# Gathered whole-array products in one attention stage, ternary weights made once, an earlier softmax and a store by batch

## The edit

Splat's fills are moved to two slots of each twelve (every sixth slot), several to a slot, with an order among those of one slot, and the value product of a unit is made in one piece. In all strip stages the first, opening products of the shifted scores come ahead of the slot's scores, the layernorm's statistics and rows are spread one to a slot, and the row reciprocals get a second buffer. Feed-forward weights are loaded and made ternary once, at the start of the first stage. In the experts stage, masking and exponential of the second softmax come earlier on VectorE and ScalarE, and TensorE makes shared pair 9 and the third shared output ahead of its transposes. The last experts stage stores each batch when it is complete, in place of one store after all.

```diff
 def build_big_attention(...):
+            for tile, source in zip((ffn_w[:, :, :], c.ffn_bias[:, :], ffn_affine[:, :, :]), ffn_dram):
+                sp.dma_start(tile, source).then_inc(ffn_loaded.sem, 16)
...
             def start():                               # TensorE
                 transpose_x(0, (TB, OTB))
+                ffn_mean()
...
                 project(0, 2)
+                ffn_shift()
...
             def start():                               # VectorE
                 norm.moments(dve, 0)
                 norm.rows(dve, 0)
+                sum_weights()
                 scale_bias(0, 0, 0)
+                make_ternary()
                 copy_v(0, 0)
+                shift_bias()
...
 def build_strips(c, kind, ins):
-    V_LAG = LANES + E_LAG + (2 if selected else 1)
-    V_GAP = 1
-    ROWS_LAG = V_LAG + V_GAP + 2
-    OUT_LAG = ROWS_LAG + {"rope": 2, "splat": 3, "differential": 16}[kind]
+    gathered = kind == "splat"
+    V_LAG = LANES + E_LAG + (4 if gathered else 2 if selected else 1)
+    V_GAP = 0 if gathered else 1
+    ROWS_LAG = V_LAG + (LANES if gathered else V_GAP + 2)
+    OUT_LAG = ROWS_LAG + {"rope": 2, "splat": 6, "differential": 16}[kind]
...
-    MOMENTS, NORMED, FIRST_T, PROJECT = {"rope": (-44, -42, -38, -34), "differential": (-60, -57, -52, -48),
-                                         "splat": (-90, -87, -82, -78)}[kind]
-    FED_MOMENTS, FED_NORMED, FED_T, FED_Y = (MOMENTS - at for at in ((19, 16, 11, 7) if kind == "splat" else (18, 15, 10, 6)))
+    MOMENTS, FIRST_T = {"rope": (-50, -38), "differential": (-66, -52), "splat": (-73, -62)}[kind]
+    FED_MOMENTS, FED_T, FED_Y = (MOMENTS - at for at in ((19, 7, 1) if gathered else (18, 8, 4)))
+    NORMED, FED_NORMED = MOMENTS + 2 * NT + 2, FED_MOMENTS + 2 * NT + 2
+    MADE = {"rope": -34, "differential": -48, "splat": -56}[kind]
-    ARGUED, BENT = -62, -40
+    ARGUED, BENT = -36, -24
...
+        step = 0 if gathered else 1
         if fed:
-            plan += [(start + FED_T + k, "fT", b, k) for k in range(KD)]
-            plan += [(start + FED_Y + 2 * half, "fy", b, half) for half in range(2)]
+            plan += [(start + FED_T + step * k, "fT", b, k) for k in range(KD)]
+            plan += [(start + FED_Y + 2 * step * half, "fy", b, half) for half in range(2)]
...
             for part in wide(n):
-                plan.append((at, what, b, part))
-                at += 2
+                plan.append((at + 2 * step * part, what, b, part))
+            at += LANES // 2 if gathered else 2 * len(wide(n))
         for g in range(NG):
             first = start + g * span
-            plan += [(first - 3 - 2 * (len(strips) - i), f"{what} strip", b, g) for i, what in enumerate(strips)]
+            for i, what in enumerate(strips):
+                before = 8 - 6 * i if gathered else 3 + 2 * (len(strips) - i)
+                plan.append((first - before, f"{what} strip", b, g))
...
+        order = ("values", "rows", f"{topped} top strip", "q strip", "k strip", "k2 strip")
+    plan.sort(key=lambda f: (f[0], rank(f[1])))
...
-            if fed:
-                for n in ("ffn_w", "ffn_bias", "ffn_affine"):
-                    after(pe, ffn_loaded[n], 16)
-                make_ffn_weights()
             for slot in range(first_slot, last_slot + 1):
+                if 0 <= slot - E_LAG < lanes:
+                    open_shifted(slot - E_LAG)
                 if 0 <= slot < lanes:
                     scores(slot)
                 if 0 <= slot - E_LAG < lanes:
                     shifted_scores(slot - E_LAG)
                 u, at = divmod(slot - V_LAG, LANES)
-                if at == 0 and 0 <= u < units:
+                if not gathered and at == 0 and 0 <= u < units:
...
 def build_moe(c, ins, out_dram=None):
+            if out_dram is not None:
+                for b in range(B):
+                    after(sp, sig["y_added"], units - B + b + 1)
+                    sp.dma_start(out_dram[b].rearrange("(t p) d -> p t d", p=P),
+                                 c.x_cols(b, 0, TURN).rearrange("p (t d) -> p t d", t=NT)).then_inc(stored.sem, 16)
...
             shared_pair(7)                             # TensorE
             shared_pair(8)
+            shared_pair(9)
+            shared_output(2)
             after(pe, once["soft_ready"], 1)
             transpose_entries(soft, once["softT_filled"], once["softT_ready"])
-            shared_pair(9)
-            shared_output(2)
...
             silu_pair(7)                               # ScalarE
-            silu_pair(8)
             after(act, once["arg_ready"], 2)
             nc.scalar.activation(dense[:, :, :], dense[:, :, :], ACT.Exp).then_inc(once["exp_done"].sem, 1)
+            silu_pair(8)
+            silu_pair(9)
             copy_entries(softT, once["softT_filled"], once["softT_ready"])
...
             add_shared(1)                              # VectorE
+            mask_entries()
             multiply_pair(7)
             shares()
+            soften()
             multiply_pair(8)
-            soften()
             multiply_pair(9)
```

More of the change, by code:

```diff
@@ L120, in __init__ @@
         self.eye = sb("strip_eye", [P, P // NT], BF16)
+        self.ffn_scaled = sb("ffn_scaled", [P, KD, D])
+        self.ffn_bias = sb("ffn_bias", [1, 2 * D])
         self.masks_made = False
@@ L198, in __init__, with stats, variance @@
         self.xT_ready = c.counter("xT_ready", KD)
-    def moments(self, dve, turn, batch=None, twice=False):
+    def stats(self, dve, turn, batch, t):
+        nc = self.c.nc
+        nc.vector.bn_stats(self.c.stats[:, t, :], self.c.x_cols(batch, t * D, D)).then_inc(self.stats_done.sem, 1)
+    def variance(self, dve, turn, twice=False):
         c, nc = self.c, self.c.nc
-        batch = turn if batch is None else batch
-        for t in range(NT):
-            nc.vector.bn_stats(c.stats[:, t, :], c.x_cols(batch, t * D, D)).then_inc(self.stats_done.sem, 1)
         dve.wait_ge(self.stats_done.sem, self.stats_done.at(turn, NT))
@@ L212, in moments, with row, rows @@
         nc.vector.tensor_scalar(c.var_eps[:, :], c.mean_var[:, :, 1], grow, floor, ALU.mult, ALU.add).then_inc(self.var_ready.sem, 1)
-    def rows(self, dve, turn, batch=None):
-        c, nc = self.c, self.c.nc
-        batch = turn if batch is None else batch
-        dve.wait_ge(self.rstd_ready.sem, self.rstd_ready.at(turn, 1))
+    def moments(self, dve, turn):
+        for t in range(NT):
+            self.stats(dve, turn, turn, t)
+        self.variance(dve, turn)
+    def row(self, dve, turn, batch, t):
+        c, nc = self.c, self.c.nc
+        if t == 0:
+            dve.wait_ge(self.rstd_ready.sem, self.rstd_ready.at(turn, 1))
+        nc.vector.tensor_scalar(c.xn[:, t, :], c.x_cols(batch, t * D, D), c.mean_var[:, t, 0:1], c.rstd[:, t:t + 1],
+                                ALU.subtract, ALU.mult).then_inc(self.xn_ready.sem, 1)
+    def rows(self, dve, turn):
         for t in range(NT):
-            nc.vector.tensor_scalar(c.xn[:, t, :], c.x_cols(batch, t * D, D), c.mean_var[:, t, 0:1], c.rstd[:, t:t + 1],
-                                    ALU.subtract, ALU.mult).then_inc(self.xn_ready.sem, 1)
+            self.row(dve, turn, turn, t)
     def pool(self, pool, turn):
@@ L341, in build_big_attention @@
     y_added = c.counter("big_y_added", 1, credit=1)
+    ffn_loaded = c.counter("ffn_loaded", 48)
+    abs_done = c.counter("ffn_abs_done", 1)
+    mean_filled = c.counter("ffn_mean_filled", 1)
+    ternary_ready = c.counter("ffn_ternary_ready", 1)
+    shift_filled = c.counter("ffn_shift_filled", 1)
+    ffn_chain = Chain(c, "ffn_chain")
     QV, K, S0, TB, OTB, Y0 = 0, 1, 2, 4, 5, 6
     with ExitStack() as ctx:
+        ffn_w = c.sb("ffn_w", [P, KD, D], ctx=ctx)
+        ffn_affine = c.sb("ffn_affine", [P, 2, KD], ctx=ctx)
+        ffn_limit = c.sb("ffn_limit", [P, 3], ctx=ctx)
         w = c.sb("big_w", [P, 2, PACK0], ctx=ctx)
@@ L453, in transpose_x, with ffn_mean, ffn_shift @@
                 norm.tensor(pe, banks)
+            def ffn_mean():
+                pe.wait_ge(abs_done.sem, abs_done.at(0, 1))
+                nc.tensor.matmul(c.bank[:, S0, 0:1], c.all_ones[:, :], ffn_limit[:, 0:1], start=True, stop=True)\
+                  .then_inc(mean_filled.sem, 1)
+            def ffn_shift():
+                pe.wait_ge(ternary_ready.sem, ternary_ready.at(0, 1))
+                for k in range(KD):
+                    last = nc.tensor.matmul(c.bank[0:1, TB, 0:D], ffn_affine[:, 1, k:k + 1], ffn_w[:, k, :],
+                                            start=(k == 0), stop=(k == KD - 1))
+                last.then_inc(shift_filled.sem, 1)
             def start():
                 transpose_x(0, (TB, OTB))
+                ffn_mean()
                 pe.wait_ge(norm.xT_ready.sem, norm.xT_ready.at(0, KD))
@@ L594, in copy_pT, with sum_weights, make_ternary, shift_bias @@
                   .then_inc(pt_ready.sem, 1)
+            def sum_weights():
```

(130 more changed lines are left out.)

45 lines of the change are left out of this document (15 added, 30 removed).

## What the kernel has to compute

```python
x = x + big_attention(layernorm(x))          # 16 heads of 128
x = x + ffn(layernorm(x))                    # ternary weights: clip(round(w / mean|w|), -1, 1)
x = x + differential_attention(layernorm(x)) # two softmax maps per head
x = x + ffn(layernorm(x))                    # the same weights again
x = x + splat_attention(layernorm(x))
x = x + moe(layernorm(x))
x = x + rope_attention(layernorm(x))
x = x + moe(layernorm(x))

# splat attention: two softmaxes per head of 16 columns, blended
scores = q @ k.T / 4
std = softmax(causal(scores)) @ v
gsa = softmax(causal(scores + 0.3 * splat_attn)) @ v   # splat_attn from exp and tanh features of q and k
out = ((1 - blend) * std + blend * gsa) @ Wo

# moe: routing, then a second softmax within each of 8 experts' 8 entries
flat = keep_top6(softmax(x @ gate_weight.T))[:, inv_mapping]
soft = softmax(where(flat == 0, -1e9, flat), axis=-1)
y = sum over experts of expert(x, soft) * flat.sum(-1)
y = y + silu(x @ sh_gate.T) * (x @ sh_up.T) @ sh_down.T
```

## Baseline

| what | value |
|---|---|
| median of the timed runs | 3630.47 us |
| profiled execution, its own time | 3637.93 us |
| its span | 3636.3 us |
| granted TensorE clock, mean | 0.955 |
| TensorE (PE) busy | 3445.1 us, 95% |
| VectorE (DVE) busy | 1742.8 us, 48% |
| ScalarE (ACT) busy | 1105.8 us, 30% |
| GpSimd (POOL) busy | 418.2 us, 11% |
| store of the result, 2048 KB, issue to landing | 7.5 us |

### Profiler output for the unedited kernel

One profiled execution on the slowest core, in us unless ns is written; L12 is line 12 of the kernel. 1 busy time (PEld: TensorE's weight loads), 2 busy tenths in 40 slices (PEclk: granted clock), 3 DMA queues, 4 the chain that ended last, 5 costly groups with the idle time before them and its releaser, 6 DMA issues. The chain is left out here.

```text
span 3636.3 us, 51293 instructions
## 1 busy us (share of the span) xinstructions
PE 3445.1 (95%) x19198; PEld 2023.2 (56%) x19198; DVE 1742.8 (48%) x6264; ACT 1105.8 (30%) x2251; POOL 418.2 (11%) x569
## 2 busy tenths in 40 slices
PE   8999999997999998799999979999989998899998
PEld 5666666664555554555565554444446665444444
DVE  4455554554566563455655453333346554333333
ACT  2333333331355453244545521000004453100000
POOL 0000000001133243022231210000000000000000
PEclk9999999997799998799999989999999998999999
DMA  2111111110000000000000011222100001122111
GB/s 68 51 39 52 46 42 49 46 46 20 1 1 1 1 1 18 7 1 1 2 1 1 1 56 18 46 33 47 18 16 1 1 2 57 13 33 47 32 32 32
DMA packets 32835, 89.13 MB, mean 25 GB/s; under 512 B 6004, under 2 KB 9716, under 8 KB 30328
## 3 DMA queue, kind: packets, MB, share of 16 engines
q1 hardware_dynamic: 29160, 76.38, 9.2%
q0 software_dynamic: 3472, 9.97, 0.9%
HBM read 67.33 MB, written 2.10 MB: 19 GB/s over the span
## 5 line engine op out<-in xcount | busy, mean ns | idle before, releaser
L2149 DVE CUSTOM_DVE_ANT_0 splat_added<-bank,strip_mask 128x384 f32<-128x384 f32 (+3 forms) x512 | 227.4, 488 | 189.2 <-PE bank L1795 188.5
L2149 DVE CUSTOM_DVE_ANT_0 differential_added<-bank,strip_mask 128x384 f32<-128x384 f32 (+3 forms) x512 | 229.6, 488 | 154.2 <-PE bank L1795 150.6
L1795 PE MATMUL bank<-differential_k_strip,differential_q_strip 32*128 32x512 f32 (+3 forms) x1024 | 265.3, 495 | 5.6 <-DVE differential_q_rows L2149 4.6
L592 DVE COPY big_pT<-bank 128x128 f32<-128x128 f32 (+3 forms) x256 | 125.4, 490 | 300.1 <-PE bank L423 300.1
L1823 PE MATMUL bank<-differential_top_strip,differential_k_strip 32*128 32x512 f32 (+3 forms) x1024 | 262.6, 476 | 1.4 <-ACT differential_pT L1907 1.4
L2699 ACT ACTIVATE moe_silu<-bank 128x512 f32<-128x512 f32 x64 | 38.3, 598 | 738.9 <-PE bank L2594 738.9
L529 ACT ACTIVATE big_probs<-big_masked,big_neg_max 128x128 f32<-128x128 f32 (+3 forms) x256 | 142.7, 558 | 355.3 <-DVE big_neg_max L579 355.3
L1907 ACT ACTIVATE splat_pT<-bank 128x512 f32<-128x512 f32 (+1 forms) x384 | 188.3, 525 | 199.7 <-PE bank L1823 198.4
L1907 ACT ACTIVATE differential_pT<-bank 128x512 f32<-128x512 f32 (+1 forms) x384 | 186.7, 525 | 202.3 <-PE bank L1823 201.8
L402 PE MATMUL bank<-x_normed_T,big_w 128*128 128x512 f32 x512 | 244.1, 600 | 0.8 <-ACT x_normed_T L241 0.7
L2587 PE MATMUL bank<-moe_xeT,moe_w 128*128 128x512 f32 x512 | 236.8, 605 | 0.0
(11 more groups left out here) (389 smaller groups left out, 6760.3 us busy)
## 6 DMA issues: line engine op xcount, KB each, us to landing
big_w<-in_big_w SPq DMA_DIRECT2D x64, 449.0 KB, 3.2
moe_w<-in_moe_w SPq DMA_DIRECT2D x16, 1248.0 KB, 5.6
moe_rep<-moe_softT SPq DMA_DIRECT2D x128, 128.0 KB
big_wo<-in_big_wo POOLq DMA_DIRECT2D x64, 128.0 KB, 2.3
moe_sw<-in_moe_shared SPq DMA_DIRECT2D x2, 1088.0 KB, 5.3
out<-x_resid SPq DMA_DIRECT2D x1, 2048.0 KB, 7.5
x_resid<-in_x POOLq DMA_DIRECT2D x1, 1536.0 KB, 7.7
x_resid<-in_x SPq DMA_DIRECT2D x1, 512.0 KB, 3.9
```

What stands on the lines that cost most here:

```text
L592: nc.vector.tensor_copy(pT[:, slot, 0:i + 1, i * P:(i + 1) * P], c.bank[:, TB, 0:(i + 1) * P].rearrange("p (j q) -> p j q", q=P))\
L1795: last = nc.tensor.matmul(bank[:, at:at + (i + 1) * P], queries[rows, i * P:(i + 1) * P], keys[rows, 0:(i + 1) * P], start=True, stop=True)
L2149: last = nc.vector.tensor_tensor_reduce(scratch, bank[:, at:at + width], mask[:, T - width:T], 1.0, -3e38, ALU.add, ALU.max, top)
```

## Measured

The kernel now needs 1.0% less time.

The changed kernel takes 3591.37 us (median of 4 runs, 3585.45 to 3596.26) where the kernel before takes 3628.62 us beside it; the ratio is 0.9896, with a 95% interval of 0.9876 to 0.9917. So the change saves 37 us of the forecast 62, and the time lies inside the forecast range. The traces show single executions; the one of the kernel before, at 3637.93 us, took longer than any of its timed runs, so the stages of the two traces differ by 50 us in all and not by 37.

The account below looks back on a forecast made before the run. The prediction took the kernel to be bound by TensorE, busy for 95% of the span; its terms, 30 + 16 - 3 + 15 + 4 = 62 us, gave 3568 us, between 3520 and 3608.

Parts of the forecast that it names:

- gathering: Splat: whole-array products put into two slots of every twelve end fewer overlaps of strip products; at most about 50 us, net 30.
- the softmax: Experts: a shared pair and an output ahead of TensorE's wait for moe_soft (16.1 us, twice 8.1) cover it; 15 us.
- the prologues: Differential's and splat's starts: ternary-weight waits go, half of that was cover, and the second batch's feed leaves splat's; 16 us.
- the store: End of the kernel: the last store shrinks from 2048 KB to 512 KB after the end; 4 us.
- third and fourth products that wait for a bank to drain: Splat's gathered slots: further products in one slot must wait for a bank to drain; 20 us taken back.
- the lanes' engines run dry: Splat: gathered products wait 2 us in each of 64 slots, about 130 us lost, near 3676 us; chance of slower 0.04.
- the same work in the first stage: First stage's start: the ternary weights are made there instead; 3 us taken off the prologues' 16.
- cover for the normalization: Prologues: half of the waits for ternary weights (9.5, 5.1 us and a like one in splat) hid normalization, which stays.

## Afterwards

### Why the prediction was right about gathering and the softmax, and counted too much in the sum

The prediction forecast 62 us less: 30 from gathering, 13 from the prologues and ternary weights, 15 from the earlier softmax, 4 from the store. Measured were 37 us less. Gathering, the softmax and the store gained what was forecast or more. The sum came out smaller for two reasons: the prologues brought next to nothing of their 13, and one step that was given no price, the opening products of the shifted scores ahead of the slot's scores, cost time through the granted clock of TensorE (20 us when added alone to the kernel before). Time at the full clock, called clocked time, is mean span times mean granted clock over the timed runs, and the rest of the span is the loss to the low clock: 54 us of clocked time went and 15 us of loss came. That the total stayed in the range is in part luck, since the 14 to 16 us that gathering and the softmax brought beyond their forecast covered the prologues' shortfall.

**The main cause of the gain is gathering.** With splat's whole-array products spread over the slots again, each unit's value product in two pieces as before, and all else kept, the kernel took 3635.5 us against 3593.05 for the changed kernel on the same chip: the gain of the whole change is gone. The prediction read this rightly from the kernel before, where one slot between two whole-array products took 1.25 us and two slots took 1.27 us: products on different groups of 32 rows overlap, and each whole-array product ends that. The same 4340 products of splat take 572.0 us gathered and 612.7 us spread. The Trainium skill, on the page TensorEngine Tiling (Array Packing), section Key Properties, says that a change of the tiling mode drains the array; the trace agrees in so far as fewer changes cost 40.7 us less, though no row shows a drain by itself.

The size was off. The prediction allowed at most 50 us, though its own figures (290 us of slots less 227.4 us of VectorE's maxima) leave 63, and took 20 back for third and fourth products that wait for a bank to drain. In the changed kernel's splat stage, the waits of whole-array products for a drained bank come to some 4 us:

```profile
PE bank L1753 <- ACT splat_plain_strip L1947: 1.7, 2, 0.8
...
PE bank L1753 <- ACT splat_top_strip L1940: 0.7, 3, 0.2
PE bank L1747 <- DVE splat_second L2194: 0.6, 2, 0.3
PE bank L1767 <- DVE splat_second L2194: 0.6, 2, 0.3
PE bank L1753 <- DVE splat_attn L2194: 0.6, 2, 0.3
```

Those are waits of TensorE between 1575 and 2050 us: total, times, longest. In clocked time gathering is worth 40 us (3459 against 3419), not 30. The fear that the lanes' engines run dry behind the gathered products did not come true.

**The softmax** of the experts was forecast at 15 us, twice TensorE's wait of 8.1 less a little. With its order put back alone the kernel took 3612.06 us, 19 us more: the wait came back (14.9 us in all), and the loss to the low clock rose by about 9 us beside 9 us of clocked time. **The store** of each batch by itself was forecast at 4 us: from the last output product to the end of the span it was 9.9 us before and is 5.0 now.

**The prologues were the step that failed.** For the stretches of differential and splat ahead of their first strip product the prediction counted 16 us, less 3 for the same work in the first stage, which grew by only 0.6 in the traces. It took half of the waits for the ternary weights to be cover for the normalization, and half to be gain. In differential, waits of 12.3 us for the weights went, and a wait of 11.3 us for the normalized rows stands in their place; the first strip product comes 3.4 us earlier in its stage. Even that is no more than traces of the same code differ by: the prologue before took 48.9 us in one and 44.4 us in another. The reason stands in the timelines. In the kernel before, VectorE normalized the rows only 3 us ahead of the end of TensorE's last wait for the weights:

```profile
858.83 1.38 DVE L219 TENSOR_SCALAR x_normed<-x_resid,mean_var,rstd 128x256 f32<-128x256 f32 x4 [4.88 <-POOL rstd L225]
...
861.88 1.87 PE L1682 MATMUL bank<-differential_ffn_w,differential_ffn_affine 128*1 128x256 f32 x4 [7.22 <-DVEq L2021]
```

In the changed kernel the chain to the rows is as long as it was:

```profile
853.10 0.40 DVE L215 TENSOR_SCALAR var_eps<-mean_var 128x4 f32<-128x4 f32 x1
853.42 3.64 POOL L2296 MEMSET differential_k_rows<- 128x4224 f32 x1
...
858.36 1.04 POOL L236 TENSOR_TENSOR rstd<-var_eps,minus_half 128x4 f32<-128x4 f32 x1
```

The variance is ready at 853.5 us, but its reciprocal root is GpSimd's, which is still filling the stage's tiles until 858.4 us. The same wait for GpSimd stands in the kernel before. So nearly all of TensorE's wait was cover, not half.

In splat the prologue became 10 to 11 us shorter, but no run shows that the weights had a part in it. With the next batch's feed-forward and the layernorm behind it (its feed) put back into it, the prologue took 75.3 us, where the kernel before has 71.6. TensorE's waits in it, before and then with the feed put back:

```profile
PE bank L1678 <- DVE splat_ffn_limit L2010: 4.5, 1, 4.5
PE bank L1701 <- DVE x_normed L219: 4.1, 2, 2.5
PE bank L1682 <- DVEq L2021: 2.3, 1, 2.3
```

```profile
PE bank L1753 <- DVE x_normed L226: 10.9, 3, 6.0
```

The 6.8 us of waits for the weights became 6.8 us more for the normalized rows. What shortened the prologue is that the feed left it, and that work only moved behind the first strip product. Of the 54 us of clocked time that went, gathering accounts for 40, the softmax for 9 and the store for 5, so within a few us nothing is left for the prologues. Without the feed, moreover, the low clock lasts longer in the trace. Ten-microsecond windows of the changed kernel (its second trace), from 30 us after splat's first strip product on:

```profile
1541.80:1551.80 10.00, 9.91 (x25) 5.24 (x23) 2.38 (x7) 0.00 (x0) 0.00 (x0) 0.61 0.01 2
1551.80:1561.80 10.00, 8.94 (x41) 5.61 (x41) 8.30 (x40) 1.78 (x3) 1.01 (x1) 0.56 0.00 0
1561.80:1571.80 10.00, 10.00 (x61) 7.71 (x55) 4.49 (x17) 5.29 (x10) 1.27 (x2) 0.59 0.00 0
```

and of the kernel with only that feed put back into the prologue, likewise from 30 us on:

```profile
1555.20:1565.20 10.00, 10.00 (x61) 7.69 (x61) 5.28 (x26) 3.65 (x7) 0.64 (x1) 0.50 0.00 0
1565.20:1575.20 10.00, 10.00 (x73) 7.32 (x71) 4.58 (x19) 6.74 (x13) 0.86 (x2) 0.93 0.01 2
1575.20:1585.20 10.00, 9.88 (x89) 6.83 (x89) 2.53 (x16) 5.16 (x10) 1.63 (x3) 1.00 0.00 1
```

The granted clock moves between its two levels of 1.2 and 2.4 GHz, 0.5 and 1.0 in these rows. With the feed back, it is at 0.93 forty microseconds after the first strip product; without it, it is still at 0.59 fifty microseconds after. That kernel took 3583.47 us, 0.9878 times the kernel before on its chip (0.9854 to 0.9902), against 0.9894 (0.9875 to 0.9914) for the changed one. So moving the feed out of the prologue saved nothing that the times show, where the prediction booked it as a saving; that it cost time is not shown, as the intervals overlap. Whether the sooner clock comes from the whole-array work at that place or from the stage's later start is not settled by one trace.

**The step that was left out** is that the opening products of the shifted scores come ahead of the slot's scores. The prediction did not price it. Added alone to the kernel before, this order made it 20 us slower (3647.86 us, ratio 1.0055, 1.0038 to 1.0072). Taken alone out of the changed kernel, it left a ratio of 0.9866 (0.9834 to 0.9898) against 0.9894, a gain of about 10 us that is not clear of the noise. It takes no array time: in the kernel before the clocked time stays at 3476 us, and the loss rises from 150 to 170. The cost is in the granted clock, in the traces above all in differential, where the function that holds the opening products makes none. But that function also holds the wait for ScalarE to free a bank, and this wait now stands ahead of the scores. The page's row of weight loads for differential's scores shows what ends their idle time. In the kernel before, and in it with the opening products ahead:

```profile
L1795 PEld LDWEIGHTS bank<-differential_k_strip,differential_q_strip 32*128 32x128 f32 x1024 | 125.3, 197 | 105.0 <-DVE differential_q_rows L2149 59.2
```

```profile
L1795 PEld LDWEIGHTS bank<-differential_k_strip,differential_q_strip 32*128 32x128 f32 x1024 | 133.8, 198 | 107.6 <-ACT differential_pT L1913 53.1
```

The idle time is nearly the same, its end has passed from VectorE's maxima to ScalarE's exponentials. With the same 3808 products, differential took 548.9 us at a clock of 0.92 before the step and 563.3 us at 0.90 with it; in the changed kernel it took 554.7 us, and 545.3 us once the step was taken out. These are single traces, and the step is not all that sets this time: the changed kernel with only splat's products spread has the same differential, with the moved wait and the same end of the idle time, and took 549.4 us. That stage began at 891.6 us where the changed kernel's began at 895.1. So it is shown that the step slowed the kernel before by 20 us through the clock; that the moved wait in differential does it is only argued, and stays mixed with the moments at which the stages begin.

The parts do not add up exactly. About 42 us from gathering, 19 from the softmax, 5 from the store and 3 from differential's prologue, less 20 for the order of the opening products as measured in the kernel before, leave 49 us, against 37 and 39 in the two sets of runs of the changed kernel. What takes the other 10 is open; the feed that left splat's prologue may have a part in it, which the runs do not show.

### What to carry to other kernels

Where small products overlap on row groups of the array, count how often a whole-array product breaks them, and gather those products; here it was worth 42 us of 3630, and the waits for banks that it makes were a tenth of that. For a kernel bound by TensorE, split each stage's time into length times granted clock and the rest before and after a change: the first tells what was saved, the second what the clock took back, and a stage with the same products can differ in the second alone by 18 us of 550. When a function is moved ahead in an engine's order, its waits move too, also in stages for which it makes no work. And before a wait is booked as a gain, look for the chain that ends just ahead of it: here a wait of 11.3 us took the place of 12.3.

### What the runs showed of the hardware that was not expected

- The same 3808 products of differential took from 545.3 to 563.3 us in different programs, and about 505 to 508 us less the loss to the low clock. The changed kernel in two traces, and the two kernels that differ from it only in later stages (the softmax put back, the feed put back), agreed to 0.2 us (554.7 to 554.9). A third such kernel, with splat's products spread, took 549.4 us after an earlier start of the stage. So the loss repeats from trace to trace, but the stage's own instructions alone do not fix it.
- The granted clock was at its lower level in a stretch in which TensorE was busy almost throughout. In the changed kernel's differential it was busy for 19.33 of 20 us at a granted clock of 0.50:

```profile
1400.00:1420.00 20.00, 19.33 (x92) 9.43 (x81) 1.34 (x4) 7.48 (x16) 8.19 (x10) 0.50 0.00 1
```
